# A written-out order for two attentions, the shared MLP and sixteen experts

### What does this kernel compute?

```python
h = tok(x)                               # (16, 256, 256) -> (16, 128, 256)
h = h + attn0(layernorm(h))              # 16 heads, window of 64 keys
h = h + ffn0(layernorm(h))
h = h + attn1(layernorm(h))              # 16 heads, causal
h = h + ffn1(layernorm(h))

# ffn0(x): 16 experts, 2 for each token, 320 slots for each expert, width 352
output_tokens = gathered.reshape(N, K, d).sum(axis=1)
return x + _mlp(x, sw_gate, sw_up, sw_down) + output_tokens.reshape(b, s, d)
# _mlp(h, wg, wu, wd): silu(h @ wg) * (h @ wu) @ wd, for the experts and for the shared MLP

# ffn1(x): 64 experts, 3 for each token, 128 slots for each expert, width 1024
h = gelu(jnp.einsum('ecd,edh->ech', buf, w1) + b1[:, None, :])
y = jnp.einsum('ech,ehd->ecd', h, w2) + b2[:, None, :]
```

### Which lines change?

Loop bodies and loops are replaced by one written-out list of calls per engine, from the first convolution to the routing of the second layer; the 64 experts keep their loop. The three job banks are used in turn through both attentions, the shared MLP and the experts, by one list `JOB_ORDER`. The shared MLP is now done by pairs (256 tokens) and all eight pairs stand ahead of the experts, the first of them among the last pair of the first attention. Nothing stands on TensorE between the last expert and the second attention. `ffn_in` and `scatter_i` have two buffers, the experts' rows three in place of two, their transposes two in place of one, their results four in place of two. `h` is read back from `stream` pair by pair, and each pair's norm waits for its own part.

```diff
-    GROUPS = N // BANK
-    GROUPS_BEFORE = GROUPS // 2
+    SHARED_EARLY = 8
-        ffn_in = sb("ffn_in", [P, 2, ROW])
+        ffn_in = sb("ffn_in", [P, 2, 2, ROW])
-        yrows = [part(NCT * D).rearrange("p (s d) -> p s d", s=NCT) for _ in range(2)]
+        yrows = [part(NCT * D).rearrange("p (s d) -> p s d", s=NCT) for _ in range(4)]
-            rowsT = ctx_b.enter_context(nc.sbuf_tensor("rowsT", [P, DC, C0], F32))
+            rowsT = ctx_b.enter_context(nc.sbuf_tensor("rowsT", [P, 2, DC, C0], F32))
-        erows = early[:, 0:2 * NCT * ROW].rearrange("p (u s d) -> p u s d", u=2, s=NCT)
+        erows = early[:, 0:3 * NCT * ROW].rearrange("p (u s d) -> p u s d", u=3, s=NCT)
...
+        JOB_ORDER = (
+            (0, 0, CONV1), (0, 0, CONV0), (0, 1, CONV0), (0, 1, CONV1), (0, 0, TURN), (0, 0, K), (0, 0, Q), (0, 2, CONV0),
...
+        job_place = {job: (n % len(job_bank), n // len(job_bank)) for n, job in enumerate(JOB_ORDER)}
...
             sp.wait_ge(e_added, 16 * NCT * NE0)
-            sp.dma_start(h[:, 0:2, :], stream_rows[:, 0:2, :]).then_inc(h_loaded, 16)
-            sp.dma_start(h[:, 2:B, :], stream_rows[:, 2:B, :]).then_inc(h_loaded_rest, 16)
+            for p in range(PAIRS):
+                sp.dma_start(h[:, 2 * p:2 * p + 2, :], stream_rows[:, 2 * p:2 * p + 2, :]).then_inc(h_loaded[p], 16)
...
+            def shared_gate_up(p, j):
+
+                f, m = FT[j]
+                pe.wait_ge(L0.input_kept, p + 1)
+                bk, full = new_job(SHARED, p, GATE_UP + j)
+                for n, w in enumerate((sw_gate, sw_up)):
+                    for c in range(DC):
+                        last = pe.matmul(bk[0:m, n * D:(n + 1) * D], w[:, c, f:f + m], all_inT[:, c, 2 * P * p:2 * P * (p + 1)],
+                                         start=c == 0, stop=c == DC - 1)
+                last.then_inc(full, 1)
...
+            turn_probs(L0, 7, 0, 1); turn_probs(L0, 7, 0, 2); turn_probs(L0, 7, 0, 3); project_out(L0, 6); count(L0, 5)
+            shared_gate_up(0, 0); values(L0, 7, 0); turn_probs(L0, 7, 1, 0); turn_probs(L0, 7, 1, 1); turn_probs(L0, 7, 1, 2)
+            turn_inverse(L0, 7); turn_probs(L0, 7, 1, 3); turn_ffn_in(L0, 6); spread_inverse(L0, 7); route(L0, 6); values(L0, 7, 1)
+            shared_gate_up(0, 1); project_out(L0, 7); shared_gate_up(0, 2); shared_gate_up(1, 0); shared_gate_up(1, 1); count(L0, 6)
+            shared_down(0); turn_ffn_in(L0, 7); shared_gate_up(1, 2); route(L0, 7); shared_gate_up(2, 0); shared_gate_up(2, 1)
+            shared_gate_up(2, 2); count(L0, 7); shared_down(1); shared_gate_up(3, 0); shared_gate_up(3, 1); shared_gate_up(3, 2)
...
             def expert_input(L, i):
 
-                wait(dve, L.scattered, 16 * 2 * L.K * i)
+                wait(dve, L.scattered[i % 2], 16 * 2 * L.K * (i // 2))
```

More of the change, by code:

```diff
@@ L106, in __init__ @@
         self.mix_done = sem(f"mix_done_{n}")
-        self.scattered = sem(f"scattered_{n}")
+        self.scattered = [sem(f"scattered_{n}{b}") for b in range(2)]
         self.normed_ready = sem(f"normed_ready_{n}")
@@ L131, in __init__ @@
         self.rstd_ready = [sem(f"rstd_ready_{n}{w}") for w in norms]
-        self.job_full = [sem(f"job_full_{n}{b}") for b in range(3)]
-        self.job_free = [sem(f"job_free_{n}{b}") for b in range(3)]
+class Jobs:
+    def __init__(self, n):
+        self.n = n
 def build(nc, a, out):
@@ L255, in build @@
         down_w = [part(NFT * D).rearrange("p (j d) -> p j d", j=NFT) for _ in range(2)]
[L256 to L259, removed]
-        yrows = [part(NCT * D).rearrange("p (s d) -> p s d", s=NCT) for _ in range(2)]
+        hidT = [part(NFT * C0).rearrange("p (j n) -> p j n", j=NFT) for _ in range(2)]
+        silu = [part(C0) for _ in range(2)]
+        yrows = [part(NCT * D).rearrange("p (s d) -> p s d", s=NCT) for _ in range(4)]
+        shT = [part(NFT * 2 * P).rearrange("p (j n) -> p j n", j=NFT) for _ in range(2)]
+        sh_act = [part(2 * P) for _ in range(NFT)]
         w1_sb = [arena[:, s * SLOT1:s * SLOT1 + DC * F1].rearrange("p (c f) -> p c f", c=DC) for s in range(RING1)]
@@ L325, in build @@
         L0, L1 = layers
-        sh_gu, sh_silu, sh_hid, sh_y, sh_add = (sem(s) for s in ("sh_gu", "sh_silu", "sh_hid", "sh_y", "sh_add"))
+        sh_silu = sem("sh_silu")
         ew_in = [sem(f"ew_in{s}") for s in range(2)]
         ed_in = [sem(f"ed_in{s}") for s in range(2)]
-        er_in = [sem(f"er_in{s}") for s in range(2)]
+        er_in = [sem(f"er_in{s}") for s in range(3)]
         slot_steps = sem("slot_steps")
[L332 to L335, removed]
+        e_slots, e_added, h_stored = (sem(s) for s in ("e_slots", "e_added", "h_stored"))
+        h_loaded = [sem(f"h_loaded{p}") for p in range(PAIRS)]
+        e_gu, e_silu, e_hid = (sem(s) for s in ("e_gu", "e_silu", "e_hid"))
         dw1_in = [sem(f"dw1_in{s}") for s in range(RING1)]
@@ L356, in job_places @@
[L356 to L367, removed]
+        job_full = [sem(f"job_full{b}") for b in range(len(job_bank))]
+        job_free = [sem(f"job_free{b}") for b in range(len(job_bank))]
@@ L369, in last_of @@
+        job_place = {job: (n % len(job_bank), n // len(job_bank)) for n, job in enumerate(JOB_ORDER)}
+        for L in (L0, L1, SHARED, EXPERTS):
+            L.jobs = {(i, k): place for (n, i, k), place in job_place.items() if n == L.n}
         def last_of(L, jobs):
@@ L453, in load_down, with load_gate_up @@
[L453 to L457, removed]
+            def load_gate_up(e):
+                u = e % 2
+                wait(sp, e_gu, NFT * (e - 1))
+                s = ew_in[u]
+                sp.dma_start(gate_w[u], a["L0_ffn_w_gate"][bass.ds(e, 1)].rearrange("a (c p) f -> p (a c) f", c=DC)).then_inc(s, 16)
+                sp.dma_start(up_w[u], a["L0_ffn_w_up"][bass.ds(e, 1)].rearrange("a (c p) f -> p (a c) f", c=DC)).then_inc(s, 16)
@@ L495, in _ @@
                 fill_zeros(rows1, fill1, FILLS[1] * (i - 4) // (PAIRS - 4), FILLS[1] * (i - 3) // (PAIRS - 4))
[L498 to L508, removed]
+            for b in range(2):
+                sp.wait_ge(L0.scattered[b], 16 * K0 * PAIRS)
+            for e in range(3):
+                load_rows(e)
             stream_rows = stream[0:N].rearrange("(b p) d -> p b d", p=P)
-            sp.wait_ge(sh_add, 2 * GROUPS_BEFORE)
+            sp.wait_ge(L0.input_added, PAIRS)
+            wait_read(sp, SHARED, *((p, SHARED_DOWN) for p in range(SHARED_EARLY)))
             sp.dma_start(stream_rows, h[:, :, :]).then_inc(h_stored, 16)
[L514 to L519, removed]
+            for e in range(NE0):
+                if e + 3 < NE0:
+                    load_rows(e + 3)
+                if e + 2 < NE0:
+                    load_gate_up(e + 2)
+                    load_down(e + 2)
             sp.wait_ge(e_added, 16 * NCT * NE0)
-            sp.dma_start(h[:, 0:2, :], stream_rows[:, 0:2, :]).then_inc(h_loaded, 16)
-            sp.dma_start(h[:, 2:B, :], stream_rows[:, 2:B, :]).then_inc(h_loaded_rest, 16)
-            sp.wait_ge(sh_y, 2 * GROUPS)
+            for p in range(PAIRS):
+                sp.dma_start(h[:, 2 * p:2 * p + 2, :], stream_rows[:, 2 * p:2 * p + 2, :]).then_inc(h_loaded[p], 16)
+            wait_written(sp, SHARED, (PAIRS - 1, SHARED_DOWN))
             def load_w1(e, u, first):
@@ L559, in _ @@
             sp.dma_start(out.rearrange("b p d -> p b d"), h[:, :, :]).then_inc(h_final, 16)
-            sp.wait_ge(L1.scattered, 16 * 2 * K1 * PAIRS)
+            for b in range(2):
+                sp.wait_ge(L1.scattered[b], 16 * K1 * PAIRS)
             for u in range(RING1):
@@ L620, in ln_scale @@
             def ln_scale(L, w, i):
-                wait(pool, L.moments_ready[w], i + 1)
+                pool.wait_ge(L.moments_ready[w], i + 1)
                 settle(pool, i)
@@ L628, in scale_tokens @@
             def scale_tokens(i):
-                wait(pool, L0.tok_normed, i + 1)
+                pool.wait_ge(L0.tok_normed, i + 1)
                 if i == 0:
@@ L635, in shift_tokens @@
             def shift_tokens(i):
-                wait(pool, L0.tok_scaled, i + 1)
+                pool.wait_ge(L0.tok_scaled, i + 1)
                 g.tensor_tensor(h[:, bass.ts(i, 2), :], tok[:, :, :], over(beta[:, :], 1, [P, 2, D]), ALU.add).then_inc(L0.h_ready, 1)
@@ L643, in scatter @@
                     pool.wait_ge(L.fill, 16 * FILLS[L.n])
-                wait(pool, L.scatter_ready, i + 1)
+                pool.wait_ge(L.scatter_ready, i + 1)
                 settle(pool, i)
@@ L652, in add_input @@
             def add_input(i):
-                wait(pool, L0.ffn_ready, i + 1)
+                pool.wait_ge(L0.ffn_ready, i + 1)
                 hp = h[:, bass.ts(i, 2), :]
[L656 to L664, removed]
-                    ln_scale(L0, 0, i + 1)
-                if there(i - 2, PAIRS):
-                    add_input(i - 2)
-                    scatter(L0, i - 2)
-                if there(i + 2, PAIRS):
```

(229 more changed lines are left out.)

836 lines of the change are left out of this document (439 added, 397 removed).

### What did one profiled run look like?

The page is one execution under the profiler, slowest core; times in us unless marked ns, Lnnn a source line. Parts: engine busy times, 40 slices in busy tenths (PEclk is TensorE's granted clock), DMA queues, the critical chain, the costliest instruction groups (busy, mean ns, idle before and its releaser), DMA issues.

```text
span 1222.8 us, 23443 instructions
## 1 busy us (share of the span) xinstructions
PE 1095.0 (90%) x7264; PEld 893.1 (73%) x7264; DVE 501.8 (41%) x2640; ACT 509.9 (42%) x1880; POOL 323.5 (26%) x319
## 2 busy tenths in 40 slices
PE   5999988698999999879989735999999999999996
PEld 4777776455666666457767525999999999999995
DVE  3688886422232322247898641222222222222221
ACT  1987789211111111069999702322332233322331
POOL 4144333200423334110423222222222222222222
PEclk8998899798999999989999857999999999999998
DMA  9823000004656563390100026999999999999990
GB/s 329 319 106 114 20 19 33 20 28 137 137 129 153 122 160 43 82 386 22 46 13 16 12 75 226 319 322 305 316 317 320 311 304 317 313 323 307 314 318 9
DMA packets 151788, 218.92 MB, mean 179 GB/s; under 512 B 15214, under 2 KB 124229, under 8 KB 151200
## 3 DMA queue, kind: packets, MB, share of 16 engines
q1 hardware_dynamic: 132768, 203.40, 48.8%
q0 software_dynamic: 18944, 14.62, 7.2%
HBM read 184.74 MB, written 43.09 MB: 186 GB/s over the span
## 4 chain that ended last, share of the span: by engine, by line
PE 61%; DVE 14%; issue 8%; DMA 7%; POOL 5%; ACT 3%; SPq 1%; POOLq 0%; DVEq 0%; ACTq 0%
PE bank L1066 19%; PE bank L1079 18%; PE bank L1006 6%; POOL rows L648 4%; PE bank L963 4%; PE bank L1017 3%; DVE probs L1402 3%; DMA rows<-ffn_in,scatter_i 2%; ACT probs L1142 2%; PE bank L973 2%; DMA early<-rows 2%; PE bank L759 2%; DMA stream<-arena,slot_token 2%; PE bank L1052 1%; PE bank L846 1%
## 5 line engine op out<-in xcount | busy, mean ns | idle before, releaser
L1315 ACT ACTIVATE dhidT<-bank,b1T 128x128 f32<-128x128 f32 x512 | 146.3, 369 | 308.2 <-PE bank L1066 308.2
L1066 PE MATMUL bank<-probsT,arena 128*128 128x128 f32 x2048 | 240.9, 276 | 0.0
L1066 PEld LDWEIGHTS bank<-probsT,arena 128*128 128x128 f32 x2048 | 235.4, 193 | 0.5 <-DVE probsT L1737 0.4
L1079 PE MATMUL bank<-arena,dhidT 128*128 128x256 f32 x1024 | 231.4, 379 | 0.0
L1079 PEld LDWEIGHTS bank<-arena,dhidT 128*128 128x128 f32 x1024 | 189.8, 190 | 23.2
L1142 ACT ACTIVATE probs<-probs,neg_max 128x128 f32<-128x128 f32 x512 | 197.8, 392 | 6.9 <-DVE neg_max L1402 6.8
L712 POOL DMA_INDIRECT out<-probsT,slot_token x64 | 98.6, 1540 | 375.7 <-DMA out<-probsT,slot_token 326.5
L1754 DVE TENSOR_TENSOR probsT<-bank,b_wide 128x256 f32<-128x256 f32 x64 | 27.2, 424 | 346.4 <-PE bank L1079 346.4
L648 POOL DMA_INDIRECT rows<-ffn_in,scatter_i x80 | 79.9, 998 | 209.6 <-DVE scatter_i L1544 180.3
L683 POOL DMA_INDIRECT stream<-arena,slot_token x48 | 72.5, 1511 | 174.3 <-DVE arena L1708 162.3
L1402 DVE CUSTOM_DVE_ANT_0 probs<-bank,mask 128x128 f32<-128x128 f32 x512 | 112.6, 283 | 13.9 <-PE bank L780 13.3
(11 more groups left out here) (154 smaller groups left out, 1310.4 us busy)
## 6 DMA issues: line engine op xcount, KB each, us to landing
arena<-L_ffn_w SPq DMA_DIRECT2D x128, 1024.0 KB, 7.3
rows<-zeros SPq DMA_DIRECT2D x13, 1024.0 KB, 9.8
drows<-rows SPq DMA_DIRECT2D x64, 132.0 KB, 7.5
arena<-L_ffn_w_gate SPq DMA_DIRECT2D x16, 352.0 KB, 3.9
arena<-L_ffn_w_up SPq DMA_DIRECT2D x16, 352.0 KB, 4.5
early<-rows SPq DMA_DIRECT2D x16, 264.0 KB, 2.7
early<-x SPq DMA_DIRECT2D x8, 512.0 KB, 5.8
arena<-L_ffn_w_down SPq DMA_DIRECT2D x16, 256.0 KB, 3.2
```

Source lines behind the costliest of these rows:

```text
L1066: mm = pe.matmul(bank[2 + 2 * (u % 2) + half][:, jj * P:(jj + 1) * P], w1_sb[u][:, c, j * P:(j + 1) * P], drowsT[:, u % 2, c, :], start=c ...
L1079: last_ = pe.matmul(bank[6 + u % 2][:, 0:D], dhidT[:, u % 2, j, :], w2_sb[u][:, j, :], start=j == 0, stop=j == J1 - 1)
L1315: last_ = act.activation(dhidT[:, u % 2, j, :], bank[2 + 2 * (u % 2) + half][:, jj * P:(jj + 1) * P], ACT.Gelu, bias=b1T[:, j, bass.ds(e, 1)])
```

### What were the times without the change?

| what | value |
|---|---|
| median of 3 runs | 1226.96 us (1225.93 to 1229.83) |
| profiled execution, time and span | 1224.77 us, 1222.8 us |
| PE busy | 1095.0 us, 90% of the span |
| DVE, ACT, POOL busy | 41%, 42%, 26% |
| mean granted TensorE clock | 0.946 |
| first attention | to about 238 us |
| shared MLP, first half | 239 to 275 us |
| sixteen experts | 276 to 483 us |
| shared MLP, second half | 484 to 518 us |
| second attention, with routing | 522 to 731 us |
| 64 experts | 746 us to the end |

### What happened to the run time?

Faster: a run takes 5.2% less time than it did.

The changed kernel takes 1161.95 us (median of 4 runs, 1161.08 to 1163.67) against 1226.45 us before: 64.5 us less, a ratio of 0.9475 (0.9448 to 0.9502). The forecast was 1193 us, 1176 to 1211 us.

The account below looks back on a forecast made before the run. TensorE was taken to set the time nearly everywhere. Some 36 us off, 19 us net paid back, 5.8 us for buffers and 8 us for order were given as about 33 us off: 1193 us, range 1176 to 1211 us.

Parts of the forecast that it names:

- the order of the calls inside the two attentions: Inside both attentions: the freer order of calls was valued at 8 us off, an estimate from their 7% idle.
- The seam after the first attention filled with shared products: Behind the first attention: all eight shared pairs there fill 13 us of idle and remove 3 us of slow clock.
- The open way from the last expert to the second attention: Before the second attention: TensorE has nothing there, near 22 us of wait against 4.4 us before, stated as 19 us net cost.
- its slower outcome: Fixed three-bank order doubles both attentions' idle, some 30 us; open seam adds slow clock; about 1232 us; slower given 0.08.
- The second buffers: End of the second attention: the last pair's input no longer waits for the scatter before it, about 5.8 us off.
- The shared MLP's own waits and the experts' start and idle: Shared MLP's hidden-row waits 5.6 us off; experts' start about 9 us of idle and slow clock, their later idle 5 us.

### Why the direction was right and the size was half

- **The main cause: the order of the calls inside the two attentions.** The forecast valued it at 8 us, by an estimate from 7% idle in mid-body. It is 36.8 us of the 64.5 us gained: the kernel with the second attention put back in its old order, all else as changed, took 1182.83 us against 1161.95 us (20.9 us), and the first attention's order is worth 15.9 us (1189.18 us with its old order and the shared MLP behind it, less 1173.31 us with its new order and the shared MLP behind it). This is the step that failed, a term with the right sign and less than a quarter of its size: 28.8 of the 31 us by which the forecast was too slow.
- **Why that term was too small.** Seven per cent is the idle of the steady middle (in the second attention 2.0 of 30 us, from 600 to 630 us). Over the whole of that attention TensorE idled 24.5 of 191.6 us, 13%, and its last 44 us alone idled 9.5 us, at a clock of 0.81; in the new order as many products, within a few, took 33.15 us there at 1.00. That the last pairs have too little beside them is the likely reason, read from the order and not tested by itself. And idle was not the only loss: the granted clock over that stretch was 0.91, and in the new order the same products took 156.0 us in place of 167.1 us at a clock of 0.98. Half of what the new order gains there is not waiting that went, but products that run at the higher clock. In the first attention 7.5 us of repeated waits for the experts' input went: they stayed at 7.3 us with the old order and second buffers, and were 0.1 us with the new order. Idle and clock went and came back together with the order in every run, and none parted the two. The Trainium skill, "TensorE: Matmul & The Clock Gate", Part 1: The HAM clock gate, says that "the default state is throttled, and activity releases the throttle"; as a mean over the stage the trace agrees, 0.91 with 24.5 us of idle and 0.98 with 15.1 us.
- **The seam after the first attention filled with shared products: right, and over-sized.** The forecast took 16 us off for idle and slow clock there; with the shared products taken out of the last pair and put behind it the kernel took 1173.31 us, so it is 11.4 us. In that run the seam was 11.56 us at a clock of 0.50.
- **The open way from the last expert to the second attention: right in kind, with a wait forecast too long.** The forecast says 19 us net, but its own figures, near 22 us less 4.4, make 17.6, and with 19 its terms add to 31 us and not to the 33 it takes off. With four of the eight pairs put back behind the experts the kernel took 1146.44 us, 15.5 us less than the change. The wait itself was 14.07 us where 22 us were forecast: the sum had the pool's issues for the last two experts behind the last product, and those of the last but one were already done beside it (from 463.74 to 468.88 us, the last product ending at 470.0). Part of the 15.5 us is the slow clock behind the wait, which the forecast counted only in its slower outcome.
- **The second buffers: right in place, smaller there than forecast.** Forecast at 5.8 us, at the end of the second attention alone. The kernel before with only these buffers took 1218.9 us against 1226.19 us, 7.3 us less (3.6 to 10.8 by the interval). The profiles show about half of it: the way from the last output projection to the 64 experts fell from 32.4 to 28.9 us, as TensorE's wait for the last input fell from 9.8 to 6.2 us. Where the rest lies stays open. In the first attention the repeated wait for the input stayed at 7.5 us: there the scatter was not what it waited for. The Trainium skill, "Perfetto Trace Analysis", Optimization Strategy, says that the same gap repeating on the engine that should be saturated can mean too few buffers; here a second buffer left that gap as it was, and the measurement decides.
- **The shared MLP's own waits and the experts' start and idle: near the forecast, but not run apart.** Forecast at 20 us. With both attentions in their old order the changed kernel is 15.8 us below the kernel before; adding the 15.5 us of the open seam and taking off the 7.3 us of the buffers leaves 24 us. The stages of the two traces give 18 us: 19.2 us from the first attention to the second, with 10.4 us of longer wait before the second added and 11.4 us of filled seam taken off. Cut where 703 products of the experts are left (300.8 us before, 290.2 us after), 15.8 us of these 18 lie in the shared MLP and the experts' start, where 14.6 were forecast, and 2.4 us in the later experts, where 5 were forecast: their idle fell from 8.6 to 4.0 us, but their clock from 1.00 to 0.98. No run parts them.
- **The way it was to end slower, a fixed order through three banks that doubles the attentions' idle, did not come.** In the second attention the idle fell from 24.5 to 15.1 us with the same three banks.

### What carries over to other kernels?

A loop body that fits the middle pairs can cost most at an end of the loop, as in the last 44 us of the second attention here: measure idle over the whole stage, not in mid-body, and add the products' slow clock, which in the second attention was as large as the idle that the new order removed. Work that does not depend on a seam belongs in it, but there may be two seams: half of the shared MLP filled the first one, and the other half was worth 15.5 us more at the second. A wait that repeats in every body is not proof of a missing buffer; give it the buffer alone and see whether it moves, and try the order of the calls as well.

### What was not expected of the hardware?

A short wait of TensorE can cost more than its length, and need not. In the kernel before, one body of the first attention waited 1.76 us for its input and the products after it ran at a lower granted clock. The windows up to that wait's end, behind it, a little later, and behind the same wait of the next body, 1.18 us long:

```profile
85.00:90.40 5.40, 3.64 (x23) 2.92 (x21) 3.84 (x15) 5.08 (x16) 4.93 (x7) 1.00 0.11 39
90.40:96.60 6.20, 5.92 (x60) 4.55 (x61) 5.69 (x43) 3.90 (x18) 2.17 (x3) 0.62 0.01 3
...
100.00:106.00 6.00, 6.00 (x57) 4.54 (x59) 5.45 (x32) 4.97 (x21) 0.00 (x0) 1.00 0.36 96
...
117.45:123.00 5.55, 5.27 (x67) 4.35 (x68) 5.45 (x41) 4.45 (x22) 2.17 (x3) 1.00 0.00 0
```

0.62 is a mean over a stretch at 1.2 and at 2.4 GHz. The values products, 32 of them, took 1.94 us there and 1.08 us in a body at full clock, and the sixteen score products 1.65 in place of 1.15 us. The body that waited 1.38 us fell to 0.63 in the same way, and those that waited 1.18 and 1.17 us stayed at 1.00. But the length of the wait does not decide alone: in the changed kernel the products behind a wait of 1.85 us in the first attention and of 2.20 us in the second ran at 1.00. What does decide is not shown here. At the end of the second attention the kernel before stayed at the lower level (0.50) from 697 to 710 us with TensorE busy for 10.13 of 13 us, and the changed kernel ran its own last 15.15 us there at 1.00, busy for 13.64 us. Both had some idle there; the longest waits just ahead were 2.54 and 2.10 us in the one and 0.63 us in the other.
